# Layout of the one-hot keys in a graph-convolution kernel: four slots interleaved, or one slot contiguous

**Trace summary.** The page is one execution under the profiler, slowest core; times in us unless marked ns, Lnnn a source line. Parts: engine busy times, 40 slices in busy tenths (PEclk is TensorE's granted clock), DMA queues, the critical chain, the costliest instruction groups (busy, mean ns, idle before and its releaser), DMA issues.

```text
span 847.7 us, 10902 instructions
## 1 busy us (share of the span) xinstructions
PE 799.1 (94%) x4346; PEld 415.1 (49%) x4346; DVE 365.7 (43%) x709; ACT 334.6 (39%) x639; POOL 107.8 (13%) x113
## 2 busy tenths in 40 slices
PE   2999999989799799999999999999979999989997
PEld 0455555545355455555554444445435567534443
DVE  7776666763336411123431100100675656953221
ACT  1665556526645375565661312411223226300000
POOL 8002342630000000000000000000560010210000
PEclk9999999989899899999999999999989999989999
DMA  8000000033523422212310012200921013011111
GB/s 300 6 4 3 5 21 22 2 157 97 166 75 109 154 66 84 87 56 75 115 60 20 14 63 75 75 13 1 390 65 64 1 51 109 1 50 50 49 50 44
DMA packets 20695, 60.40 MB, mean 71 GB/s; under 512 B 4282, under 2 KB 7139, under 8 KB 20380
## 3 DMA queue, kind: packets, MB, share of 16 engines
q1 hardware_dynamic: 18396, 46.51, 17.1%
q0 software_dynamic: 2240, 13.05, 3.8%
HBM read 50.83 MB, written 8.40 MB: 70 GB/s over the span
## 4 chain that ended last, share of the span: by engine, by line
PE 76%; DVE 10%; ACT 6%; DMA 4%; issue 2%; POOL 1%; SPq 0%; ACTq 0%; DVEq 0%; POOLq 0%
PE psum L1571 18%; PE psum L1548 17%; PE psum L1427 13%; PE psum L1661 10%; PE psum L1599 8%; DMA stage<-in_W 4%; PE psum L1487 3%; PE psum L1390 3%; DVE arena L734 2%; ACT junk L1164 2%; DVE arena L886 1%; ACT arena L1044 1%; ACT arena L1161 1%; ACT junk L1022 1%; PE psum L1591 1%
## 5 line engine op out<-in xcount | busy, mean ns | idle before, releaser
L1548 PE MATMUL psum<-arena 128*128 128x417 f16 (+3 forms) x864 | 156.9, 343 | 4.5 <-DVE arena L755 4.5
L1571 PE MATMUL psum<-arena 128*128 128x512 f16 (+1 forms) x720 | 155.9, 379 | 0.0
L1427 PE MATMUL psum<-arena 128*128 128x320 f16 x418 | 129.0, 459 | 0.1
L1548 PEld LDWEIGHTS psum<-arena 128*128 128x128 f16 (+1 forms) x864 | 86.8, 101 | 73.6 <-DVE arena L755 4.9
L659 DVE TENSOR_TENSOR arena<-arena 128x1280 f16<-128x1280 f16 x105 | 92.7, 897 | 46.3 <-PE psum L1427 46.2
L1571 PEld LDWEIGHTS psum<-arena 128*128 128x128 f16 (+1 forms) x720 | 72.2, 100 | 82.7
L1661 PE MATMUL psum<-arena 128*128 128x512 f16 (+1 forms) x480 | 107.6, 385 | 0.6 <-DVE arena L903 0.6
L1487 PE MATMUL psum<-adj,arena 128*128 128x417 f16 (+2 forms) x480 | 90.4, 350 | 3.3 <-issue 3.3
L1599 PE MATMUL psum<-arena,adj 128*128 128x512 f16 (+3 forms) x400 | 89.9, 385 | 0.0
L1661 PEld LDWEIGHTS psum<-arena 128*128 128x128 f16 (+1 forms) x480 | 48.8, 102 | 57.9 <-issue 3.6
L1487 PEld LDWEIGHTS psum<-adj,arena 128*128 128x128 f16 (+1 forms) x480 | 47.8, 100 | 44.7 <-issue 8.7
(11 more groups left out here) (243 smaller groups left out, 673.1 us busy)
## 6 DMA issues: line engine op xcount, KB each, us to landing
stage<-in_W SPq DMA_DIRECT2D x32, 384.0 KB, 3.2
stage<-in_W SPq DMA_DIRECT2D x22, 512.0 KB, 3.3
arena<-in_x SPq DMA_DIRECT2D x18, 512.0 KB, 10.4
stage<-in_WT SPq DMA_DIRECT2D x12, 512.0 KB, 3.6
out<-arena POOLq DMA_DIRECT2D x9, 512.0 KB, 2.9
adj_rest_dram<-arena POOLq DMA_DIRECT2D x1, 3200.0 KB, 11.4
arena<-adj_rest_dram POOLq DMA_DIRECT2D x1, 3200.0 KB, 14.5
stage<-in_WpdT SPq DMA_DIRECT2D x16, 135.5 KB, 2.3
```

The costliest lines, as they stand in the source:

```text
L1427: ins = T.matmul(bank[j][:, 0:KEYS], src_hot[:, n % SRING, :], key_hot[:, n % KRING // KG, :, n % KG], start=(n == WFIRST[w]), stop=False, ...
L1548: ins = T.matmul(bank[3 * (mt % 2) + j][0:m, 0:n], w1_slot[mt][:, wp, k, 0:m], t1T[tp][:, k, n0:n0 + n], start=(k == 0 and q == 0), stop=( ...
L1571: ins = T.matmul(bank[2 * (t % 3) + j][0:m, :], hT[hp][0:K, k, t * P:t * P + m], w2_slot[k][0:K, wp, j * 512:(j + 1) * 512], start=(k == 0 ...
```

**Starting point.**

| what | value |
|---|---|
| time of the runs | 847.72, 848.22 and 850.02 us; median 848.22 |
| span of the profiled execution | 847.7 us |
| busy over the span | PE 799.1 us (94%), DVE 365.7, ACT 334.6, POOL 107.8 |
| stage of the slots (first to last start of line 1427) | 27.4 to 172.0 us |
| busy from 23 to 160 us, a stretch of 137 us | PE 135.6, DVE 93.6, ACT 86.5, POOL 34.7 |
| granted TensorE clock in that stretch | 1.00 |

**Computes.**

```
x: (1250, 1024) f32; src, dst: (40000,) int32, dst sorted
deg = count of edges into each node, self-loops included;  inv = rsqrt(deg)
def gcn(x, W, b):                       # twice: 1024 -> 1500 -> 1024, relu between
    msg = (x @ W)[src] * (inv[src] * inv[dst])[:, None]
    return segment_sum(msg, dst) + b
x = x + gcn(relu(gcn(layernorm(x), W1, b1)), W2, b2)
y = layernorm(x)
x = x + y @ W.T + (top-1 of 4 experts, each y @ Wd.T @ Wu.T, weighted by its softmax)
```

**Change tried.** The key one-hots are stored slot by slot: the 320 keys of a slot lie next to each other, where before the same key of four slots lay next to each other. The matmul's moving operand was read at a step of four 2-byte elements and is now read at a step of one. The compare of VectorE still covers four slots, 1280 elements. Its iota shrinks from 1280 to 320 elements, read four times; each slot key is stored twice, and the compare reads that pair again and again, 160 times per slot. The copy that fills the slot keys writes twice as many elements, once.

```diff
-        key_hot = c.take(KRING * KEYS).rearrange("p (g n s) -> p g n s", s=KG, n=KEYS)
+        key_hot = c.take(KRING * KEYS).rearrange("p (g s n) -> p g s n", s=KG, n=KEYS)
...
-        slot_key = c.take(NG * KG)
-        key_iota = c.take(KG * KEYS).rearrange("p (n s) -> p n s", s=KG)
+        slot_key = c.take(NG * KG * 2).rearrange("p (s two) -> p s two", two=2)
+        key_iota = c.take(KEYS)
...
-            gp.iota(key_iota, [[1, KEYS], [0, KG]], base=0, channel_multiplier=0,
+            gp.iota(key_iota, [[1, KEYS]], base=0, channel_multiplier=0,
...
-                V.tensor_copy(slot_key[:, 0:NSLOT], bank[4][:, 0:NSLOT]).then_inc(S_["turned_used"], 1)
+                V.tensor_copy(slot_key[:, 0:NSLOT, :], bank[4][:, 0:NSLOT].unsqueeze(2).to_broadcast([P, NSLOT, 2]))\
+                    .then_inc(S_["turned_used"], 1)
+                iota_pairs = key_iota.rearrange("p (n two) -> p n two", two=2).unsqueeze(1)\
+                    .to_broadcast([P, KG, KEYS // 2, 2])
...
-                    V.tensor_tensor(key_hot[:, g % (KRING // KG)], key_iota,
-                                    slot_key[:, KG * g:KG * g + KG].unsqueeze(1).to_broadcast([P, KEYS, KG]),
-                                    ALU.is_equal).then_inc(S_["key_made"], 1)
+                    V.tensor_tensor(key_hot[:, g % (KRING // KG)].rearrange("p s (n two) -> p s n two", two=2),
+                                    iota_pairs, slot_key[:, KG * g:KG * g + KG, :].unsqueeze(2)
+                                    .to_broadcast([P, KG, KEYS // 2, 2]), ALU.is_equal).then_inc(S_["key_made"], 1)
...
                         ins = T.matmul(bank[j][:, 0:KEYS], src_hot[:, n % SRING, :],
-                                       key_hot[:, n % KRING // KG, :, n % KG],
+                                       key_hot[:, n % KRING // KG, n % KG, :],
```

More of the change, by code:

```diff
@@ L650, in short_path @@
                 if NG * KG > NSLOT:
-                    V.memset(slot_key[:, NSLOT:], 0.0)
-                V.tensor_copy(slot_key[:, 0:NSLOT], bank[4][:, 0:NSLOT]).then_inc(S_["turned_used"], 1)
+                    V.memset(slot_key[:, NSLOT:, :], 0.0)
+                V.tensor_copy(slot_key[:, 0:NSLOT, :], bank[4][:, 0:NSLOT].unsqueeze(2).to_broadcast([P, NSLOT, 2]))\
+                    .then_inc(S_["turned_used"], 1)
+                iota_pairs = key_iota.rearrange("p (n two) -> p n two", two=2).unsqueeze(1)\
+                    .to_broadcast([P, KG, KEYS // 2, 2])
                 dve.wait_ge(S_["turned_used"], 1)
@@ L672, in long_path @@
                         dve.wait_ge(S_["slow_used"], w * NCH + c + 1)
-                        V.tensor_scalar(src_hot[:, 0, :], key_iota[:, 0:P, 0], src_col[:, bass.ds(c, 1)], None,
+                        V.tensor_scalar(src_hot[:, 0, :], key_iota[:, 0:P], src_col[:, bass.ds(c, 1)], None,
                                         ALU.is_equal)
-                        V.tensor_scalar(key_hot[:, 0, :, 0], key_iota[:, :, 0], win_key[:, bass.ds(w, 1)],
+                        V.tensor_scalar(key_hot[:, 0, 0, :], key_iota, win_key[:, bass.ds(w, 1)],
                                         key_col[:, bass.ds(c, 1)], ALU.add, ALU.is_equal)\
@@ L1458, in slow_windows @@
                             pe.wait_ge(S_["slow_made"], w * NCH + c + 1)
-                            T.matmul(bank[j][:, 0:KEYS], src_hot[:, 0, :], key_hot[:, 0, :, 0], start=False, stop=True,
+                            T.matmul(bank[j][:, 0:KEYS], src_hot[:, 0, :], key_hot[:, 0, 0, :], start=False, stop=True,
                                      skip_group_check=True).then_inc(S_["slow_used"], 1)
```

**Outcome.** The kernel now needs 4.4% less time.

| what | before | after |
|---|---|---|
| median of the runs | 848.72 us (847.72 to 850.02) | 811.97 us (810.06 to 813.00) |
| ratio after to before | | 0.956, 95% interval 0.9538 to 0.9582 |
| span of the profiled execution | 847.7 us | 809.9 us |
| first to last start of the key matmul | 27.4 to 172.0 us | 26.7 to 133.4 us |
| first matmul of the next stage | 176.5 us | 141.1 us |

The kernel is faster by 36.8 us. The stage of the slots, from its first to its last key matmul, went from 144.6 to 106.7 us.

What follows compares the result with a forecast made beforehand. With TensorE sped up, VectorE was to bound the slot stage: 52 steps, 100 us, plus some 9 us other work, about 110 us instead of 145. That gains some 36 us, giving 812 us, range 802 to 838.

Steps and rivals of the forecast that it cites:

- What caused the gain: Key matmul: at full clock only its moving operand's step of four elements makes it slow, 284 ns for 320 columns.
- The matmul's size: Key matmul on TensorE: 320 columns at a step of one take about 135 ns, eight 1.08 us instead of 2.27.
- Not all of it could reach the end: Whole kernel: some 36 us gained, out of the 65 us that TensorE alone would have allowed.
- VectorE sets the pace of what remains: Slot stage: two compares and two gaps per eight slots, about 1.9 us; with 9 us other work, about 110 us.
- Waits between the engines eat little: Slot stage: waits between three nearly balanced engines, ScalarE close behind, should eat little more; no size given.
- The tail moves forward unchanged: After the last window: the tail and everything later move forward unchanged, as no load seems to hold them.
- The way to a slower kernel: VectorE's compare loses its packed rate re-reading key pairs: about 1.48 us each, kernel about 866 us; chance of slower 0.10.

**Why the prediction was right in its time, and only partly in its reasons.**

**What caused the gain: shown.** The kernel went from 848.7 to 812.0 us because the key matmul (one for each slot of 128 edges, 418 in all) reads its moving operand at a step of one element instead of four. With that read step alone put into the old kernel it took 812.7 us; with the step of four put back into the new one it took 848.7 us. Eight key matmuls went from 2.27 to 1.09 us. The Trainium skill, page "SBUF — State Buffer", in the note on cachelines under "Door 1: The DMA port swizzle", says that at least two hits in each 16-byte line are needed for full bandwidth, and gives eight bf16 elements, 2 bytes each, as how far one can stride for free. Our traces do not agree with this for a matmul's moving operand: at a step of four 2-byte elements, which puts two into every 16 bytes, a column took 0.89 ns, and at a step of one 0.42 ns; the measurement decides.

**The matmul's size: right.** The prediction took 135 ns for 320 neighbouring columns, from the 217 ns that 512 took elsewhere in the kernel. It was 136 ns.

**Not all of it could reach the end: right.** The prediction saw 65 us for TensorE alone and 36 us at the end. At the old and new pace of the matmuls, 418 times 148 ns is 62 us, and 36.8 us arrived. The stage of the slots took 106.7 us where the prediction had 110.

**VectorE sets the pace of what remains: the step that failed.** The prediction took VectorE's compares, two for eight slots, as the limit: two of 0.88 us and two gaps, 1.9 us, and with 9 us of other work a stage of 110 us. Neither the limit nor its size held. In the changed kernel VectorE was busy for only 29.6 of 42 us from 77 to 119 us. And the term was too large: in an unbroken row seven compares take 5.14 us, 0.73 us each, without gaps; the mean of before held compares that ran slowly beside GpSimd, and their overlap with the next. At 0.73 us throughout, 105 compares and 9 us of other work would make about 86 us, an estimate from these rows. When ScalarE's waits for GpSimd were taken away (by moving its f16 copies of the scaled rows of `x`, which need GpSimd's results, ten groups of four slots later in its order), VectorE was busy for 94.8 of 96 us, and the stage took 95 us: the last 27 compares, beside a busy GpSimd, took 1.08 us each. That kernel took 799.8 us.

**Waits between the engines eat little: wrong.** ScalarE makes those copies at fixed places in its order, a number of slots after it hands the degrees to GpSimd. In the old kernel GpSimd was ready when ScalarE came to them, and it waited 0.5 us in all. In the changed kernel it waited 17.0 us, 13.8 of them inside the stage, and the one-hots of the sources, without which TensorE cannot go on to the next slots, stood behind the wait. Two things made this wait. ScalarE came 4.7 to 4.9 us after the hand-over at the three waits inside the stage, where it had come after 8.2 to 8.5 us. And GpSimd, which had needed 6.2 to 6.5 us there from the hand-over to the first scaled tile, now needed 8.6 to 10.9 us, beside a denser row of compares. At its old pace the three waits would have been 4 to 5 us together, an estimate from these rows, so the larger part is GpSimd's slowing; no run parted the two. The wait also had a price in TensorE's clock: behind each of the three waits it was at its lower level for a while, and eight key matmuls took 2.13 us there.

So the 62 us divide thus: 36.8 us arrived, about 12 us went into these waits and the lower clock behind them (the 12.2 us that moving the copies gave back), and the remaining 13 us are what VectorE, full in that kernel, keeps from TensorE; this last share is read from its trace and was not tried alone. The prediction's VectorE term was some 15 us too large (110 us against 95), and its waits, put at nearly nothing, some 12 us too small; the two errors cancelled, and the closeness of the forecast is partly luck.

**The tail moves forward unchanged: nearly.** The next stage's first matmul came 35.4 us earlier, and the last key matmul 38.6 us. GpSimd's last scaling and subtraction still had to end ahead of it.

**The way to a slower kernel: well sized, and avoided.** The prediction feared that VectorE's compare, if it re-reads a stored pair of slot keys, loses its rate and takes 1.48 us. The price came from two rows that it calls compares; they are subtractions with a 32-bit input (lines 788 and 812), which grow by 1.03 ns an element. With one slot key read at a step of zero, in place of the stored pair re-read, a compare took 1.482 us and the kernel 881.3 us, slower than the old one. So the second copy of each key is what lets the new layout gain. The Trainium skill, page "Vector Engine (DVE) Microarchitecture Reference", section 5.1, says that with 2-byte operands a two-source operation reading one element again and again runs at 1×, and one reading a row again and again runs at two elements a tick. The traces agree: 1482 ns against 820 ns for 1280 elements.

**What to carry to other kernels.**

Compare the time per column of every matmul with that of one that reads neighbours at the same clock; if it is far higher, look at the step of the moving operand, and keep the innermost pair of 2-byte operands of VectorE when the layout is turned. When one engine of a pipeline becomes faster, look for work that other engines do at a fixed number of steps behind a hand-over: the distance in steps stays, the distance in time shrinks, and the answer can itself come later if the engine that gives it is slowed by a neighbour that now runs without pauses. A forecast that comes true needs its reasons tested as well, for here two terms were wrong by a like amount.

**What the runs showed of the hardware that was not expected.**

One GpSimd operation on 10 elements per partition took 0.21 us between spaced compares, 9.5 us beside an unbroken row of compares on VectorE, 37.4 us beside the slower, single-key compares, and 0.66 us when VectorE paused for it. The Trainium skill, page "SBUF — State Buffer", section "SBUF: two separate sides", says that a VectorE operation with two SBUF inputs and a GpSimd operation that reads SBUF share a port pair, which one of them holds for its whole instruction while the other blocks. The traces agree with such blocking, and show that one small operation can be held up over many VectorE instructions in a row. In the changed kernel this was not hidden: GpSimd's next input was there at 67.9 us, and GpSimd took it up at 72.8 us. What the delay cost the kernel stays open: with the pause it took 813.8 us, but the pause itself moved that next input to 71.6 us.

TensorE's mean granted clock, 1.00 throughout the slots before (23 to 160 us), was 0.88 from 77 to 119 us after the change: TensorE had stood idle for 6.0 us (up to 81 us) and for 2.8 us, waiting for ScalarE, and behind each of these waits the clock was at the lower of its two levels, 1.2 GHz (0.50 from 83 to 86 us, 0.51 from 104 to 107). With the copies moved it was 0.99 in the same stretch, where TensorE waited less.
